# Layer 1's products of a two-layer graph convolution made between the layers instead of in slots of layer 0, and three pairs of PSUM banks for the sums

## The chip, the cores and the metric

The kernel runs on one core of a Trainium2 chip. The metric is the device time of one execution in microseconds, the median of the runs. The engines are TensorE (PE; its weight loads are shown as PEld), VectorE (DVE), ScalarE (ACT), GpSimd (POOL) and SyncE (SP). DMAs are issued from the queues of SP, ACT and POOL.

## What is computed

Two layers of a relational graph convolution over 12,500 nodes with 128 features and 200,000 edges of 8 relations, sorted by destination; then a residual and a layer norm.

```python
def _rgcn_conv(x, src, dst, et, basis, comp, root, bias):
    W = jnp.einsum('rb,bio->rio', comp, basis)
    xw = jnp.einsum('ni,rio->nro', x, W)
    msgs = xw[src, et]
    seg = dst * N_REL + et
    summed = jax.ops.segment_sum(msgs, seg, num_segments=N_NODES * N_REL)
    cnt = jax.ops.segment_sum(jnp.ones((msgs.shape[0],), x.dtype), seg, num_segments=N_NODES * N_REL)
    mean = summed / jnp.maximum(cnt, 1.0)[:, None]
    agg = mean.reshape(N_NODES, N_REL, HIDDEN).sum(axis=1)
    return agg + x @ root + bias
h = x
for l in range(N_LAYERS):
    h_new = jax.nn.relu(_rgcn_conv(h, src, dst, edge_type, basis[l], comp[l], root[l], bias[l]))
    h = h_new + h
x = _layernorm(x + h, axis=-1)
```

## The kernel before, in words

Node features are kept transposed in SBUF (`hT`, 128 features by nodes), and so are the sums (`aggT`). A *window* is 128 nodes; there are 98. A *tile* is 128 edges; there are 1563.

**Products.** For each window, TensorE multiplies `hT` by the 128x1024 weights of the 8 relations, in two halves of 512 columns (`multiply`, L717). ScalarE copies each half from PSUM into one of six buffers (`keep_product`, L588), and SP stores 512 KB to `products` in HBM (`store_products`, L502). For layer 0 this is done for all 98 windows before the first gather; the six buffers lie in the ring that the gathers write later. In the same time VectorE and POOL make the tables that say which tile goes to which window, how edges are counted, and so on.

**The gathers.** POOL fetches, tile by tile, 128 rows of `products` by index (`gather`, L405) into a ring of 100 tiles. It waits for `landed`, which SP raises (`pass_on`, L520) when gathers have arrived and, once the ring has gone round, when ScalarE has used the tile that lies in the slot.

**The sums.** They go in 208 batches of 8 steps (`over_batches`). ScalarE multiplies each gathered tile by one over the count (`weigh_batch`, L623), VectorE makes one-hot matrices (`four_steps`, L1008), TensorE multiplies the two (`scatter`, L796), and VectorE adds the result to the window's columns of `aggT` (`add_step`, L1018). The results lie in pairs of PSUM banks: two pairs (`PB = 2`, banks 0 to 3).

**The slots.** Since the edges are sorted by destination, windows are complete one after another. A schedule made on the chip (`slots`, L964 to L989, sent through `slot_col`) has 202 slots; each holds a window that is complete by then, or a dummy. 128 slots lie in layer 0's batches (three after every sixth batch, later two after each), and 74 come after its last batch (`last_slots`). In a slot VectorE makes the new values of the window (`new_nodes`, L1036 and L1037), TensorE makes layer 1's two products and the root product (`multiply_slots`, L811 and L815, banks 4 to 6), ScalarE copies them, starts the sums of layer 1 in `aggT` (`keep_slots`, L637 and L640) and issues the store itself (L643). Before the first gather of layer 1, POOL waits until as many slots have landed as hold all the windows (L431 to L436); ScalarE goes through all 74 late slots before its first tile of layer 1.

**The end.** After layer 1's last addition VectorE (L1065) and POOL (L451, L455) make the new node values in chunks of 512 nodes, TensorE turns them and adds `x` (L831, L832), and the layer norm follows.

Each engine works through its own instructions in the order of the code and waits on semaphores. The order on VectorE between the layers is: the additions of the last batch, then `last_slots`. POOL's queue before layer 0 holds, in this order: the tables by step (L368 to L371), the two reads for the slots (L373, L375) behind a wait for those tables, 13 gathers by row of `nodes_by_tile` (L382), the stores of indices and counts, 13 gathers of counts (L397), the store of `slot_col` (L402), and then the gathers of layer 0.

Of the kernel before, what the change touches and what calls it, by code (L numbers as in the profile page):

```python
# [10 lines left out]
P = 128  # L11
# [5 lines left out]
def build(nc, x, xT, srcT, src_tail, etT, et_tail, dst_ends, dst, et, basisP, compP, root, bias, out):  # L17
# [38 lines left out]
    SLOT_BUFS = 3  # L56
    SPARSE = 192
    DENSE = 2
    assert SPARSE % UNROLL == 0 and SPARSE < BATCHES
    TURNS = SPARSE // UNROLL  # L60
    slot_batch = [b for b in range(UNROLL - 1, SPARSE, UNROLL) for _ in range(SLOT_BUFS)] + [b for b in range(SPARSE, BATCHES) for _ in range(DENSE)]
    IN_LOOP = len(slot_batch)
    DUMMY = WINDOWS
    COMPLETE_AT_LEAST = [min(WINDOWS, max(0, b * BATCH - (TILES - 1))) for b in slot_batch]
    SLOTS = max([WINDOWS] + [i + 1 + WINDOWS - c for i, c in enumerate(COMPLETE_AT_LEAST)])
    assert SLOTS > IN_LOOP and BATCHES * BATCH - (TILES - 1) >= WINDOWS
    NODES = (WINDOWS + SLOT_BUFS) * WIN
# [16 lines left out]
    products = [nc.dram_tensor(f"products{n}", ((N, NODES)[n] * RELS, H), F32).ap() for n in range(LAYERS)]  # L84
    slot_col = nc.dram_tensor("slot_col", (SLOTS + 1, 1), I32).ap()
# [6 lines left out]
    with ExitStack() as ctx:  # L92
# [6 lines left out]
        hT = sb("hT", [P, NODES])  # L99
        aggT = sb("aggT", [P, NODES + WIN])  # L100
        hnew = sb("hnew", [P, SLOT_BUFS, WIN])
# [45 lines left out]
        PB = 2  # L147
# [32 lines left out]
        at += 2 * TILES  # L180
        complete_i = ring[0:1, at:at + IN_LOOP].bitcast(I32)
        slots = ring[0:1, at + IN_LOOP:at + IN_LOOP + 5 * SLOTS].rearrange("a (k j) -> a k j", k=5)
        at += IN_LOOP + 5 * SLOTS
        slot_i = ring[0:1, at:at + SLOTS + 1].bitcast(I32)
        need = ring[0:1, at + SLOTS + 1:at + SLOTS + 2]
        assert at + SLOTS + 2 <= RING * P
        slot_stage = [S[:, 0, :], S[:, 1, :], third[:]]
# [27 lines left out]
        cols_in, slots_ready, slots_out = sem("cols_in"), sem("slots_ready"), sem("slots_out")  # L215
        h_made, slot_landed = sem("h_made"), sem("slot_landed")
# [47 lines left out]
        def over_batches(eng, body, slots_of=None):  # L264

            for b in range(UNROLL):
                body(b, b, b >= 2)
                if slots_of and b == UNROLL - 1:
                    slots_of(b, 0, SLOT_BUFS)
            turns = (SPARSE if slots_of else BATCHES) // UNROLL  # L270
            with eng.Fori(1, turns) as i:
                for u in range(UNROLL):
                    body(i * UNROLL + u, u, True)
                    if slots_of and u == UNROLL - 1:
                        slots_of(i * UNROLL + u, i * SLOT_BUFS, SLOT_BUFS, i)
            for b in range(turns * UNROLL, BATCHES):
                body(b, b % UNROLL, True)
                if slots_of:
                    slots_of(b, slot_batch.index(b), DENSE)

        def last_slots(slots_of):

            for j in range(IN_LOOP, SLOTS, BATCH):
                slots_of(BATCHES, j, min(BATCH, SLOTS - j))

        def buffer_of(first, k, turn):

            return (k, turn) if turn is not None else ((first + k) % SLOT_BUFS, (first + k) // SLOT_BUFS)

        def slot_columns(engine, j, n):  # L290
            _, cols = nc.values_load_multi_w_load_instructions(  # L291
                slot_col[bass.ds(j, n), :].rearrange("s a -> a s"), engines=[engine],
                min_val=0, max_val=(DUMMY + SLOT_BUFS - 1) * WIN, skip_runtime_bounds_check_because=TRUE_BY_SCHEDULE)
            return cols
# [25 lines left out]
        T_BANKS = (4, 5, 6, 7)  # L320
        MIX_AT = 56
        def variance(dve, v, c, link):
# [27 lines left out]
        def _(pool):  # L350
# [16 lines left out]
            with nc.allow_non_contiguous_dma(reason="tables by step"):  # L367
# [91 lines left out]
        def _(sp):  # L459
# [73 lines left out]
            for L in layers:  # L533
                if L.n == 0:
                    store_products(L)
# [302 lines left out]
        def _(dve):  # L838
# [201 lines left out]
            for L in layers:  # L1040
# [18 lines left out]
                if L.n == 0:  # L1059
                    last_slots(new_nodes)  # L1060
# [49 lines left out]
```

## Time and profile before

| | us |
|---|---|
| median of the runs (4277.73 to 4278.94) | 4278.3 |
| the profiled execution | 4275.36 |
| its span, first to last instruction | 4273.4 |
| before the first gather of layer 0 | 235.8 |
| layer 0, first gather to the end of its last | 1953.2 |
| layer 1, first gather to the end of its last | 1984.3 |
| after the last gather | 69.0 |

Busy time over the span: PE 2265.4 us (53%), DVE 1745.4 us (41%), ACT 1512.7 us (35%), POOL 3048.6 us (71%). The TensorE clock is given as a share of 2.4 GHz, so 0.50 is its lower level, 1.2 GHz; its mean over the span was 0.649. The runs lie within 0.03% of each other, and the profiled execution 0.07% below their median. A row of a group gives its instructions, their busy time and mean, and the idle time just before them with what ended it; idle time of an engine costs something only where the end of the span hangs on it.

### The profile page before, as it was taken

Reading aid. Unit: us, or ns where it says so; the run is one execution under the profiler, and the core shown is the slowest. Engines: PE = TensorE matmul, PEld = TensorE weight load, DVE = VectorE, ACT = ScalarE, POOL = GpSimd, SP = SyncE. Lnnn points to the kernel's source line nnn. Section 1 sums busy time; section 2 is a strip of 40 time slices with the busy share of each in tenths; the row PEclk is TensorE's granted clock in tenths of the full one; section 3 lists DMA queues with packets and bytes.
Section 4 is the critical chain, followed back from the end, with each engine's and each line's share of the span. In section 5 each row is a group of like instructions: output and inputs, shape, how many; then the busy total and the mean of one; then the engine's idle time right before and its main releaser. Section 6 shows DMA issues by size and latency. Waiting matters only on the chain.

```text
span 4273.4 us, 56365 instructions
## 1 busy us (share of the span) xinstructions
PE 2265.4 (53%) x8837; PEld 1711.6 (40%) x8837; DVE 1745.4 (41%) x5052; ACT 1512.7 (35%) x4297; POOL 3048.6 (71%) x3198
## 2 busy tenths in 40 slices
PE   7875555555454454555689665444444443334436
PEld 3344443434333343344444454333333333333336
DVE  5833433333333443333442454333333333333336
ACT  4553333333333333333456432222222222222225
POOL 0467777777777777777757577777777777777775
PEclk9985666666666666666799755555555555555557
DMA  8832222222222222222458222222222222222224
GB/s 284 292 121 73 77 82 83 82 83 82 82 82 73 77 82 82 83 82 83 136 193 296 92 53 53 53 53 53 53 53 53 53 53 53 53 53 53 53 53 140
DMA packets 184754, 394.30 MB, mean 92 GB/s; under 512 B 66489, under 2 KB 93845, under 8 KB 184288
## 3 DMA queue, kind: packets, MB, share of 16 engines
q0 software_dynamic: 101472, 209.20, 19.4%
q10 hardware_dynamic: 45602, 120.83, 7.5%
q1 hardware_dynamic: 37614, 63.57, 4.3%
q8 instruction: 19, 0.31, 0.0%
q14 instruction: 47, 0.39, 0.0%
HBM read 227.19 MB, written 166.98 MB: 92 GB/s over the span
## 4 chain that ended last, share of the span: by engine, by line
POOL 52%; issue 35%; PE 7%; DMA 3%; DVE 1%; ACT 1%; ACTq 1%; POOLq 0%; DVEq 0%; SPq 0%
POOL ring L405 52%; PE bank L717 4%; PE bank L811 3%; DMA ring<-products,idx 1%; DMA products<-ring 1%; DMA banded<-third 0%; DVE aggT L1018 0%; DMA W<-banded 0%; POOLq L421 0%; DVE W L331 0%; PE bank L815 0%; DMA products<-third 0%; ACTq L291 0%; DMA onehot<-x 0%; ACT S L637 0%
## 5 line engine op out<-in xcount | busy, mean ns | idle before, releaser
L405 POOL DMA_INDIRECT ring<-products,idx x3000 | 2833.8, 945 | 985.4 <-issue 908.5
L796 PE MATMUL bank<-onehot,rows 128*128 128x128 f32 x6656 | 1486.8, 402 | 1691.6 <-ACT rows L623 1542.4
L796 PEld LDWEIGHTS bank<-onehot,rows 128*128 128x128 f32 x6656 | 1323.0, 299 | 1849.3 <-issue 1441.6
L623 ACT ACTIVATE rows<-ring,relnorm 128x128 f32 x3328 | 1042.7, 389 | 2364.7 <-SPq L520 1822.6
L1018 DVE TENSOR_TENSOR aggT<-aggT,bank 128x128 f32 x3328 | 952.1, 286 | 1179.4 <-PE bank L796 830.3
L1008 DVE TENSOR_TENSOR onehot<-bank,relnorm 128x512 f32<-128x512 f32 x832 | 572.6, 688 | 1008.6 <-issue 822.4
L811 PE MATMUL bank<-W,hnew 128*128 128x512 f32 x808 | 499.7, 751 | 252.4 <-ACT S L637 231.9
L811 PEld LDWEIGHTS bank<-W,hnew 128*128 128x128 f32 x808 | 176.4, 242 | 401.7 <-ACT S L637 261.2
L637 ACT ACTIVATE S<-bank 128x512 f32<-128x512 f32 x270 | 155.7, 595 | 194.0 <-PE bank L811 128.0
L717 PE MATMUL bank<-W,hT 128*128 128x512 f32 x392 | 176.5, 611 | 41.4 <-DMA W<-banded 24.6
L1036 DVE SCALAR_TENSOR_TENSOR hnew<-aggT,hT 128x128 f32 x202 | 58.8, 291 | 243.2 <-ACT aggT L640 136.2
L588 ACT ACTIVATE ring<-bank 128x512 f32<-128x512 f32 x196 | 116.3, 597 | 105.2 <-PE bank L717 85.1
L405 POOL DMA_INDIRECT ring<-products,idx_rest x126 | 119.2, 946 | 38.4 <-issue 38.4
L815 PEld LDWEIGHTS bank<-hnew,rootW 128*128 128x128 f32 x404 | 89.5, 222 | 124.5 <-issue 124.5
L717 PEld LDWEIGHTS bank<-W,hT 128*128 128x128 f32 x392 | 75.9, 196 | 137.9 <-issue 91.1
L637 ACT ACTIVATE third<-bank 128x512 f32<-128x512 f32 x134 | 78.8, 596 | 59.4 <-PE bank L811 55.9
L815 PE MATMUL bank<-hnew,rootW 128*128 128x128 f32 x404 | 86.1, 298 | 0.0
L368 POOL DMA_DIRECT2D tile_step<-sched_i x1 | 0.9, 896 | 113.6 <-DVEq L959 113.6
L640 ACT ACTIVATE aggT<-bank,biasT 128x128 f32 x202 | 73.7, 365 | 0.0
L1037 DVE SCALAR_TENSOR_TENSOR hT<-aggT,hT x202 | 57.5, 285 | 0.2
L831 PE MATMUL bank<-ident,hT 128*128 128x128 f32 x196 | 40.0, 287 | 6.6 <-DVE hT L1065 4.0
L382 POOL DMA_INDIRECT S<-nodes_by_tile,idxg x13 | 39.0, 2997 | 4.5 <-issue 3.3
(149 smaller groups left out, 496.3 us busy)
## 6 DMA issues: line engine op xcount, KB each, us to landing
products<-S ACTq DMA_DIRECT2D x135, 512.0 KB
products<-ring SPq DMA_DIRECT2D x97, 512.0 KB, 4.3
ring<-products,idx POOLq DMA_INDIRECT x3000
products<-third ACTq DMA_DIRECT2D x67, 512.0 KB
onehot<-x ACTq DMA_DIRECT2D x24, 256.0 KB, 3.7
out<-S SPq DMA_DIRECT2D x24, 256.0 KB, 3.6
ring<-products,idx_rest POOLq DMA_INDIRECT x126
hT<-xT ACTq DMA_DIRECT2D x1, 1770.0 KB, 17.5
```

The lines of the kernel that those rows point to most:

```text
L405: g.indirect_dma_start(out=ring[0:R, slot * P:(slot + 1) * P], out_offset=None, in_=products[L.n], in_offset=bass.IndirectOffsetOnAxis(ap= ...
L588: s.activation(stage[0:n, i % STAGES, half * 512:(half + 1) * 512], bank[T_BANKS[j % len(T_BANKS)]][0:n, :], ACT.Copy).then_inc(L.staged, 1)
L623: s.activation(rows[0:R, u % 2 * BATCH + k, :], ring[0:R, bass.ds(v[2 * k + 1], P)], ACT.Copy, scale=relnorm[0:R, 1, bass.ds(b * BATCH + k ...
L637: s.activation(slot_stage[q][:, half * 512:(half + 1) * 512], bank[4 + half][:], ACT.Copy).then_inc(L.staged, 1)
L640: s.activation(aggT[:, bass.ds(cols[k], WIN)], bank[6][:, 0:WIN], ACT.Identity, bias=biasT[:, L.n:L.n + 1]).then_inc(L.agg_ready, 1)
L717: t.matmul(bank[banks[j % len(banks)]][0:w.stop - w.start, :], hT[:, w], W[:, L.n, half * 512:(half + 1) * 512], start=True, stop=True).th ...
L796: last = t.matmul(bank[2 * (u % PB) + k // 4][:, k % 4 * P:(k % 4 + 1) * P], rows[0:R, at, :], onehot[0:R, at, :], start=True, stop=True)
L811: t.matmul(bank[4 + half][:], hnew[:, q], W[:, 1, half * 512:(half + 1) * 512], start=True, stop=True).then_inc(L.multiplied, 1)
L815: t.matmul(bank[6][:, 0:WIN], rootW[:, 1, :], hnew[:, q], start=True, stop=True).then_inc(L.root_made, 1)
L1008: v.tensor_tensor(onehot[0:R, at:at + 4, :], seg_psum[0:R].unsqueeze(1).to_broadcast([R, 4, P]), keys, ALU.is_equal).then_inc(L.onehots, 1)
L1018: v.tensor_tensor(to, to, bank[2 * (u % PB) + k // 4][:, k % 4 * P:(k % 4 + 1) * P], ALU.add).then_inc(L.added, 1)
L1036: v.scalar_tensor_tensor(hnew[:, q], aggT[:, w], 0.0, hT[:, w], ALU.max, ALU.add)
```

## The change

Layer 1's products are made as layer 0's are: for all 98 windows at once, after layer 0's last addition.

- The slots go, with their schedule, their buffers, `slot_col`, `hnew`, and the dummy windows; on POOL's queue the wait for the tables, the two reads for the slots and the store of `slot_col` go with them.
- After layer 0's last addition VectorE makes the new node values in chunks of 512 nodes. TensorE waits for each chunk and makes the products of its four windows, ScalarE copies them to the six buffers in the ring, and SP stores them. The products of layer 1 go round six PSUM banks, those of layer 0 round four as before.
- After all of layer 1's products TensorE makes the root products in chunks of 512 nodes, and ScalarE starts the sums from them, as before layer 0.
- POOL's first gather of layer 1 waits for all of layer 1's stores, as in layer 0.
- The sums of both layers use three pairs of banks (`PB = 3`, banks 0 to 5).

```diff
-        PB = 2
+        PB = 3
...
-        T_BANKS = (4, 5, 6, 7)
         MIX_AT = 56
+        T_BANKS = ((4, 5, 6, 7), (0, 1, 2, 3, 4, 5))
...
                 g.dma_start(step_col.rearrange("(g p) a -> p (g a)", p=P), scol[:]).then_inc(tables_out, 16)
-                pool.wait_ge(tables_out, 48)
-                g.dma_start(complete_i[:, 0:TURNS], step_col[0:SPARSE * BATCH, :].rearrange(
-                    "(t s) a -> a t s", s=UNROLL * BATCH)[:, :, (UNROLL - 1) * BATCH]).then_inc(cols_in, 16)
-                g.dma_start(complete_i[:, TURNS:TURNS + BATCHES - SPARSE],
-                            step_col.rearrange("(b s) a -> a b s", s=BATCH)[:, SPARSE:BATCHES, 0]).then_inc(cols_in, 16)
 
...
-
-            pool.wait_ge(slots_ready, 1)
-            g.dma_start(slot_col.rearrange("(a j) c -> a (j c)", a=1), slot_i).then_inc(slots_out, 16)
...
             for L in layers:
-                if L.n == 0:
-                    pool.wait_ge(slots_out, 16)
-                    for q in range(STAGES):
-                        pool.wait_ge(L.stored[q], 16 * stored_count(q))
-                else:
-                    pool.wait_ge(layers[0].weighted, BATCHES * BATCH)
-                    _, needed = nc.values_load_multi_w_load_instructions(
-                        slot_col[SLOTS:SLOTS + 1, :].rearrange("s a -> a s"), engines=[mybir.EngineType.Pool],
-                        min_val=1, max_val=SLOTS, skip_runtime_bounds_check_because=TRUE_BY_SCHEDULE)
-                    pool.wait_ge(slot_landed, needed[0] & COUNT_BITS)
-                    pool.nop(nofuse=True)
+                for q in range(STAGES):
+                    pool.wait_ge(L.stored[q], 16 * stored_count(q))
                 turn(L, 0)
...
-                    if i == IDX_AT:
+                    if L.n == 0 and i == IDX_AT:
...
             for L in layers:
-                if L.n == 0:
-                    store_products(L)
+                store_products(L)
                 turn(L, 0, first=True)
...
-                                 bank[T_BANKS[j % len(T_BANKS)]][0:n, :], ACT.Copy).then_inc(L.staged, 1)
+                                 bank[T_BANKS[L.n][j % len(T_BANKS[L.n])]][0:n, :], ACT.Copy).then_inc(L.staged, 1)
...
-            def keep_slots(b, first, n, known=None):
...
-                        s.activation(slot_stage[q][:, half * 512:(half + 1) * 512], bank[4 + half][:], ACT.Copy
-                                     ).then_inc(L.staged, 1)
...
-            act.wait_ge(tables_out, 48)
-            act.wait_ge(slots_out, 16)
-            L = layers[0]
...
-            last_slots(keep_slots)
-            for j in range(SLOTS, SLOTS + SLOT_BUFS):
-                act.wait_ge(layers[1].stored[j % SLOT_BUFS], 16 * (j // SLOT_BUFS))
-                act.sem_inc(slot_landed, 1)
-            over_batches(act, lambda b, u, late: weigh_batch(layers[1], b, u, late))
+            for L in layers:
+                if L.n == 0:
+                    act.wait_ge(tables_out, 48)
+                else:
+                    for i in range(NODE_TILES):
+                        keep_product(L, i)
+                    for c in range(CHUNKS):
+                        start_agg(L, c)
+                over_batches(act, lambda b, u, late: weigh_batch(L, b, u, late))
...
-                w, banks = tile_nodes_of(i), T_BANKS
+                w, banks = tile_nodes_of(i), T_BANKS[L.n]
...
-            def multiply_slots(b, first, n, known=None):
...
-                    pe.wait_ge(h_made, j + 1)
-                    for half in range(2):
-                        if late:
-                            pe.wait_ge(L.staged, j * 2 - 1 + half)
-                        t.matmul(bank[4 + half][:], hnew[:, q], W[:, 1, half * 512:(half + 1) * 512],
-                                 start=True, stop=True).then_inc(L.multiplied, 1)
...
-            pe.wait_ge(layers[0].agg_ready, CHUNKS)
-            pe.wait_ge(w_kept[1], 16 * BANDS)
-            pe.wait_ge(table_kept, GROUPS)
-            over_batches(pe, lambda b, u, late: scatter(layers[0], b, u), multiply_slots)
-            last_slots(multiply_slots)
-            pe.wait_ge(layers[0].added, BATCHES * BATCH)
-            over_batches(pe, lambda b, u, late: scatter(layers[1], b, u))
+            for L in layers:
+                if L.n == 1:
+                    for i in range(NODE_TILES):
+                        if i % (CH // P) == 0:
+                            wait_made(pe, layers[0], i // (CH // P))
+                        if i == 0:
+                            pe.wait_ge(w_kept[1], 16 * BANDS)
+                        multiply(L, i)
+                    pe.wait_ge(L.staged, 2 * NODE_TILES)
+                    for c in range(CHUNKS):
+                        root_product(L, c)
+                pe.wait_ge(L.agg_ready, CHUNKS)
+                over_batches(pe, lambda b, u, late: scatter(L, b, u))
...
-            dve.wait_ge(slots_out, 16)
...
-            def new_nodes(b, first, n, known=None):
...
-                    v.scalar_tensor_tensor(hnew[:, q], aggT[:, w], 0.0, hT[:, w], ALU.max, ALU.add)
-                    v.scalar_tensor_tensor(hT[:, w], aggT[:, w], 0.0, hT[:, w], ALU.max, ALU.add).then_inc(h_made, 1)
...
             AFTER = 1
             for L in layers:
                 def body(b, u, late):
...
-                        dve.wait_ge(L.agg_ready, CHUNKS if L.n == 0 else SLOTS)
+                        dve.wait_ge(L.agg_ready, CHUNKS)
...
-                over_batches(dve, body, new_nodes if L.n == 0 else None)
+                over_batches(dve, body)
...
                 dve.wait_ge(L.added, BATCHES * BATCH)
-                if L.n == 0:
-                    last_slots(new_nodes)
-            L = layers[1]
-            for c in range(CHUNKS + 4):
-                if c < CHUNKS and not by_pool(L, c):
-                    w = nodes(c)
-                    v.scalar_tensor_tensor(hT[:, w], aggT[:, w], 0.0, hT[:, w], ALU.max, ALU.add).then_inc(L.made, 1)
-                if 2 <= c < CHUNKS + 2:
-                    variance(dve, v, c - 2, link)
-                if c >= 4:
-                    factors(dve, v, c - 4, link)
+                for c in range(CHUNKS + 4):
+                    if c < CHUNKS and not by_pool(L, c):
+                        w = nodes(c)
+                        v.scalar_tensor_tensor(hT[:, w], aggT[:, w], 0.0, hT[:, w], ALU.max, ALU.add).then_inc(L.made, 1)
+                    if L.n == 1 and 2 <= c < CHUNKS + 2:
+                        variance(dve, v, c - 2, link)
+                    if L.n == 1 and c >= 4:
+                        factors(dve, v, c - 4, link)
```

## Rows read from the trace of the kernel before

Times are microseconds from the start of the span. `x85` counts recorded instructions; SPq and ACTq are the queues that issue DMAs.

**Rows 1.** The chain that ended last, shares of the span by engine (the page's part 4).

```profile
POOL 52%; issue 35%; PE 7%; DMA 3%; DVE 1%; ACT 1%; ACTq 1%; POOLq 0%; DVEq 0%; SPq 0%
```

**Rows 2.** Waits: engine, line, waited for: us in total, times, longest us.

```profile
ACT rows L623 <- SPq L520: 1822.6, 446, 5.2
...
PE bank L796 <- DVE aggT L1018: 7.4, 4, 3.9
```

**Rows 3.** POOL's timeline: start us, duration, engine, line, what [idle before <-releaser].

```profile
235.82 0.99 POOL L405 DMA_INDIRECT ring<-products,idx  x1 [8.13 <-DMA products<-ring]
...
2188.11 0.94 POOL L405 DMA_INDIRECT ring<-products,idx_rest  x1 [0.30 <-issue]
2220.14 0.94 POOL L405 DMA_INDIRECT ring<-products,idx  x1 [31.09 <-ACTq L634]
...
2344.25 0.94 POOL L405 DMA_INDIRECT ring<-products,idx  x1 [0.30 <-issue]
2378.31 0.94 POOL L405 DMA_INDIRECT ring<-products,idx  x1 [33.12 <-SPq L520]
...
4203.48 0.94 POOL L405 DMA_INDIRECT ring<-products,idx_rest  x1 [0.30 <-issue]
```

**Rows 4.** ScalarE's timeline where the slots end.

```profile
2370.92 0.34 ACTq L643 DMA_DIRECT2D products<-S  x1
2375.88 2.44 ACT L623 ACTIVATE rows<-ring,relnorm 128x128 f32 x8 [4.85 <-issue]
```

**Rows 5.** Timeline at the end of layer 1's sums, VectorE and TensorE.

```profile
4213.86 1.71 DVE L1065 SCALAR_TENSOR_TENSOR hT<-aggT,hT 128x512 f32<-128x512 f32 x2
...
4214.61 0.80 PE L831 MATMUL bank<-ident,hT 128*128 128x128 f32 x2 [4.02 <-DVE hT L1065]
```

**Rows 6.** Layer 0's products: TensorE's timeline, and their group (page, part 5).

```profile
194.77 36.64 PE L717 MATMUL bank<-W,hT 128*128 128x512 f32 x85
...
L717 PE MATMUL bank<-W,hT 128*128 128x512 f32 x392 | 176.5, 611 | 41.4 <-DMA W<-banded 24.6
```

**Rows 7.** Stretches: busy us (instructions) of PE, PEld, DVE, ACT, POOL; PEclk, DMA share, GB/s.

```profile
2500.00:3000.00 500.00, 228.20 (x931) 201.15 (x932) 206.23 (x591) 143.02 (x457) 377.91 (x401) 0.53 0.21 53
...
4218.00:4220.00 2.00, 1.74 (x10) 1.44 (x10) 1.27 (x8) 0.23 (x1) 2.00 (x2) 0.62 0.00 0
4220.00:4222.00 2.00, 2.00 (x20) 2.00 (x20) 0.86 (x4) 0.07 (x1) 2.00 (x3) 1.00 0.43 132
160.00:175.00 15.00, 14.46 (x29) 6.41 (x30) 14.82 (x6) 9.93 (x18) 13.78 (x5) 0.85 0.74 280
190.00:205.00 15.00, 15.00 (x36) 6.65 (x35) 3.93 (x13) 10.30 (x19) 2.79 (x3) 1.00 1.01 366
```

**Rows 8.** Timeline before layer 0: ScalarE's and TensorE's stops, POOL's wait.

```profile
139.16 2.06 ACT L588 ACTIVATE ring<-bank 128x512 f32<-128x512 f32 x4 [10.85 <-DMA products<-ring]
139.21 0.55 POOL L373 DMA_DIRECT2D ring<-step_col  x1 [18.45 <-DMA step_col<-scol]
...
139.81 3.78 PE L717 MATMUL bank<-W,hT 128*128 128x512 f32 x4 [8.70 <-ACT ring L588]
...
160.54 5.63 PE L717 MATMUL bank<-W,hT 128*128 128x512 f32 x8 [8.11 <-ACT ring L588]
```

**Rows 9.** TensorE's timeline: layer 0's root products.

```profile
238.21 23.36 PE L723 MATMUL bank<-hT,rootW 128*128 128x512 f32 x50
```

**Rows 10.** VectorE's groups from 236 to 2189 us: the slots' additions.

```profile
L1036 DVE SCALAR_TENSOR_TENSOR hnew<-aggT,hT 128x128 f32 x124 | 35.9, 289 | 122.1 <-issue 93.8 <-ACT aggT L640 18.3 <-DVE aggT L1018 9.9
L1037 DVE SCALAR_TENSOR_TENSOR hT<-aggT,hT x124 | 35.2, 284 | 0.1
```

**Rows 11.** Groups: POOL's gathers before layer 0, and VectorE's scans.

```profile
L382 POOL DMA_INDIRECT S<-nodes_by_tile,idxg x13 | 39.0, 2997 | 4.5 <-issue 3.3 <-DMA S<-nodes_by_tile,idxg 1.1
...
L935 DVE TENSOR_TENSOR_SCAN aggT<-aggT,rows 125x1600 f32<-125x1600 f32 x8 | 28.4, 3552 | 0.3
...
L397 POOL DMA_INDIRECT aggT<-counts,idxg x13 | 12.4, 952 | 24.8 <-DMA aggT<-counts,idxg 16.1 <-DMA counts<-rows 7.5 <-issue 1.2
```

More of the change, by code:

```diff
@@ L55, in build @@
     UNROLL = 6
[L56 to L67, printed above, removed]
     def width(c):
@@ L83, in build @@
     counts = nc.dram_tensor("counts", (TILES, R), F32).ap()
-    products = [nc.dram_tensor(f"products{n}", ((N, NODES)[n] * RELS, H), F32).ap() for n in range(LAYERS)]
-    slot_col = nc.dram_tensor("slot_col", (SLOTS + 1, 1), I32).ap()
+    products = [nc.dram_tensor(f"products{n}", (N * RELS, H), F32).ap() for n in range(LAYERS)]
     idxT = nc.dram_tensor("idxT", (R, TILES), I32).ap()
@@ L179, in build @@
         et_all = ring[:, at + TILES:at + 2 * TILES].bitcast(I32)
[L180 to L187, printed above, removed]
+        assert at + 2 * TILES <= RING * P
         at = 0
@@ L262, in stores, with over_batches @@
             return sum(moves(c) for c in range(k, upto, 4))
-        def over_batches(eng, body, slots_of=None):
+        def over_batches(eng, body):
             for b in range(UNROLL):
                 body(b, b, b >= 2)
-                if slots_of and b == UNROLL - 1:
-                    slots_of(b, 0, SLOT_BUFS)
-            turns = (SPARSE if slots_of else BATCHES) // UNROLL
+            turns = BATCHES // UNROLL
             with eng.Fori(1, turns) as i:
@@ L273, in over_batches @@
                     body(i * UNROLL + u, u, True)
-                    if slots_of and u == UNROLL - 1:
-                        slots_of(i * UNROLL + u, i * SLOT_BUFS, SLOT_BUFS, i)
             for b in range(turns * UNROLL, BATCHES):
                 body(b, b % UNROLL, True)
[L278 to L294, printed above, removed]
         def by_pool(L, c):
@@ L646, in _ @@
-            act.wait_ge(tables_out, 48)
-            act.wait_ge(slots_out, 16)
-            L = layers[0]
-            for b in range(2 * UNROLL):
-                weigh_batch(L, b, b, b >= 2)
-                if b == UNROLL:
-                    keep_slots(b - 1, 0, SLOT_BUFS)
-            with act.Fori(2, SPARSE // UNROLL) as i:
-                for u in range(UNROLL):
-                    weigh_batch(L, i * UNROLL + u, u, True)
-                    if u == 0:
-                        keep_slots(i * UNROLL - 1, (i - 1) * SLOT_BUFS, SLOT_BUFS, i - 1)
@@ L1023, in columns @@
                     step_col[bass.ds(b * BATCH, BATCH), :].rearrange("s a -> a s"), engines=[mybir.EngineType.DVE],
-                    min_val=0, max_val=NODES, skip_runtime_bounds_check_because=TRUE_BY_SCHEDULE)
+                    min_val=0, max_val=WINDOWS * WIN, skip_runtime_bounds_check_because=TRUE_BY_SCHEDULE)
                 return cols
-            def new_nodes(b, first, n, known=None):
-                cols = slot_columns(mybir.EngineType.DVE, first, n)
-                dve.wait_ge(layers[0].added, b * BATCH)
-                for k in range(n):
-                    j, (q, turn) = first + k, buffer_of(first, k, known)
-                    if known is not None or j >= SLOT_BUFS:
-                        dve.wait_ge(layers[1].agg_ready, j - (SLOT_BUFS - 1))
-                    w = bass.ds(cols[k], WIN)
-                    v.scalar_tensor_tensor(hnew[:, q], aggT[:, w], 0.0, hT[:, w], ALU.max, ALU.add)
-                    v.scalar_tensor_tensor(hT[:, w], aggT[:, w], 0.0, hT[:, w], ALU.max, ALU.add).then_inc(h_made, 1)
             AFTER = 1
```

64 lines of the change are left out of this document (3 added, 61 removed).

## The prediction

> **What bounds the kernel now.** I read the chain that ended last first. It is POOL for 52% of the span and "issue" for 35%; PE has 7% [rows 1]. POOL's part is the gather of line L405, 0.94 us each, and the issue nearly all the 0.30 us between two of them [rows 3]. So the span is a row of 3126 gathers, 1563 a layer, and whatever else is done costs time only where it keeps POOL from its next gather. The waits say the same of the engines behind POOL: ScalarE's weighing waited 1822.6 us for SP's report of landed gathers, while TensorE waited for VectorE's sums 7.4 us in all [rows 2].
>
> Then I read POOL's timeline for the places where the row breaks [rows 3]. In the 1563 gathers of layer 0 there is no break: from 235.82 to 2188.11 us it is 1952.29 us for 1562 steps, 1.2499 us each. Between the layers are two breaks and no more: 31.09 us of idle time before the first gather of layer 1 at 2220.14, and 33.12 us before 2378.31, after its hundredth gather. From there to 4203.48 it is 1462 steps of 1.2484 us, without slots.
>
> The first break is the wait for the last real slots. The second comes from the 74 slots left over when layer 0 is done: ScalarE works through them in program order, issues the last store at 2370.92 and weighs its first tile of layer 1 at 2375.88 [rows 4]. The ring holds 100 tiles, so POOL stops after 100 gathers until ScalarE has freed some. Together the seam between the layers costs 32.03 us (2188.11 to 2220.14, start to start) and 32.81 us (34.06 less one ordinary step), **64.8 us**.
>
> **The change: the slots leave layer 0.** The slots' 202 rounds of products, copies, sums, stores and additions go. Those inside layer 0's gathers lay beside POOL's row, which shows no break there; what they may have cost is in the step alone: 1.2499 against 1.2484 us, 1562 x 0.00146 = 2.3 us. The first 100 gathers of layer 1, beside the left-over slots, took 124.11/99 = 1.2536 us a step, 0.5 us more than at 1.2484. I take both as gains, **2.8 us**.
>
> **The new seam.** Now POOL waits for all 98 stores of layer 1's products, and the first product waits for the last addition of layer 0, because VectorE makes the new node values only after that. Start to start, from layer 0's last gather to layer 1's first:
> - Drain. The end of layer 1 shows it: last gather at 4203.48, VectorE makes the first chunks of 512 nodes at 4213.86, TensorE starts on them at 4214.61 [rows 3, 5]: 11.1 us. The same code ends layer 0 once the slots are gone.
> - Products. 98 tiles, two products of 512 columns each, each recorded as two instructions: 392 [rows 6]. With nothing in their way 85 of them took 36.64 us, 0.431 us each, so 169.0 us. VectorE's 25 chunks take 0.86 us each (1.71 for two [rows 5]) and one feeds four tiles, 6.9 us of products: hidden from the second on. ScalarE's copies and SP's stores kept up with this pace in layer 0.
> - Clock. TensorE comes out of layer 0 at the lower clock. When it began its dense work at 4214.61 the granted clock was 0.62 in the mean of 4218 to 4220 and 1.00 after, which puts some 4.9 us at the lower level (1.2 GHz); after the stop that ended at 160.54 it was 0.85 over 15 us, 4.5 us at the lower level [rows 7, 8]. Half of that is lost: 2.4 us.
> - Last store. In layer 0, from the last product's end (194.77 + 36.64 = 231.41) to the first gather at 235.82 [rows 3, 6]: 4.4 us.
>
> Sum 11.1 + 169.0 + 2.4 + 4.4 = **186.9 us**, against 64.8: 122.1 more. The 25 root products (23.36 us in layer 0 [rows 9]) and the start of the sums come after the first gather in the code; the ring covers 100 x 1.25 = 125 us, so they are free, and the second break is gone. If that cover failed, they would cost what exceeds 125 us. The new waits hold up nothing else: behind TensorE's wait for the chunks are only layer 1's products, roots and sums; on SP's queue the 98 stores stand behind layer 0's last report and the index loads, ahead of reports on gathers that cannot have begun; behind POOL's wait is the first gather, and that is the seam itself.
>
> **Three pairs of banks.** TensorE may run one batch further ahead of VectorE. It waited 7.4 us for VectorE's sums in the whole span [rows 2], none of it in POOL's way: 0, at most 0.3 us of the drain. In layer 1's products six banks in place of four change nothing, since TensorE itself set the pace with four.
>
> **Before layer 0.** VectorE's slot table goes (20 short instructions after the pair counts); the first gather waits for the products' stores, 8.13 us [rows 3], and not for the tables. On POOL's queue the wait for step_col goes (until 139.21), so the 13 gathers of nodes_by_tile begin some 18 us earlier, beside the small table writes. At just that time ScalarE waited 10.85 us for a store of products and TensorE stood 8.70 us; another stop of TensorE, 8.11 us, ended at 160.54 [rows 8]. The trace does not show what the moved gathers do to these: from -8.7 us (the first stop goes) to +8.1 (one more like the second). I take 0, as the small writes, the likely cause of the first stop, stay where they are. The three queue entries removed from POOL (two reads, one store of slot_col) have no waiter left.
>
> **Total.** 122.1 - 2.8 = +119.3 us. The profiled execution took 4275.36 us (span 4273.4 and 2.0 around it), so it would take 4394.7; the median of the runs shown is 4278.3, 2.9 above, so I forecast 4278.3 + 119.3 = **4397.6 us**.
>
> **Rivals.**
> - *The stores set the pace of the products.* 12,500 x 1024 products of 4 bytes are 51.2 MB, in 169 us 303 GB/s. In layer 0 the whole traffic was 366 GB/s at 190 to 205 us with TensorE busy throughout, and 280 GB/s at 160 to 175 [rows 7]. If 280 were the most, 183 us instead of 169: 4412. Against it: no other traffic runs in the seam, and the window at 280 holds TensorE's own slow start.
> - *POOL was held up by VectorE's slot work.* Layer 0's stretch has 124 + 124 recorded additions that read two tiles in SBUF, 35.9 + 35.2 us [rows 10]. Had each held POOL's row for its length, layer 0 would gain 71 us instead of 2.3: 4329. Against it: the step is 1.2499 us with them and 1.2484 without. The Trainium skill has this rule ("SBUF — State Buffer", section "Who interferes with whom": a VectorE instruction with two SBUF inputs contends with a GpSimd instruction that reads SBUF). The trace agrees with it before layer 0, where POOL's gathers took 2997 ns beside scans of 3552 ns and 952 ns elsewhere [rows 11], but not in the loop.
> - *Not slower:* the loop itself gets faster with three pairs of banks and no slots. To pay for the seam the step must fall by 119.3/3124 = 38 ns in both layers, to 1.21 us; from there on it is 4278 or less. Against it: layer 1 runs without slots at 1.2484 us with its engines waiting for gathers, and the step is 0.94 us of POOL's own work and 0.30 us of issue [rows 3], neither of which the change touches.
> - *The clock stays at its lower level through the products:* twice the time, 4397.6 + 169.0 - 2.4 = 4564. Against it: 1.00 at 190 to 205 us under the same instructions [rows 7].
> - *The change does not do what it says:* the products start chunk by chunk before layer 0 is done, or most are hidden. The order on VectorE, additions first and then the chunks, excludes it; up to 11 us (the drain) could go: 4387.
>
> **How the numbers follow.** The forecast has 0.84, with the open sizes before layer 0 in it; the stores' pace 0.07; the port 0.03; the loop getting faster 0.02; the clock 0.01; an earlier start 0.03. The range reaches down by the first stop (8.7) and some 3 us of the drain, to 4386, and up by the slower stores, to 4413. A measurement of this kernel can tell about 0.2%, 8.6 us: faster 0.01, same 0.02, slower 0.97.
>
> **What would show it.** The profile after should have one break in POOL's row of about 186 us at the seam and none after 100 gathers; steps of 1.248 us in both layers; 392 + 392 product instructions, those of layer 1 at 0.43 us with the clock at 1.00 but for the first 5 us; layer 0 at layer 1's clock, near 0.53 [rows 7]; the first gather within 9 us of 235.8. It is wrong if the step in layer 0 falls below 1.24, if TensorE waits for copies or stores in the seam, or if the start of the gathers moves by more than 9 us.

## The result, and the profile after

The changed kernel takes **4403.3 us** (median of 8 runs, 4398.7 to 4409.2), the kernel before 4279.0 us beside it: a ratio of 1.0289, 95% interval 1.0278 to 1.0300, or 124 us more. The forecast was 4397.6 us, with a range of 4386 to 4413, and 119.3 us more than before. The profiled execution took 4402.99 us, with a span of 4400.2 us.

The chain that ended last, shares of the span by engine, after:

```profile
POOL 55%; issue 32%; PE 8%; DMA 2%; DVE 1%; ACT 0%; POOLq 0%; ACTq 0%; DVEq 0%; SPq 0%
```

POOL's row still sets the end, as in [rows 1]: its gathers and "issue" have 87% of the chain in both kernels. Between the layers the chain now is TensorE's products of layer 1 in one piece of 171.3 us (PE: 8%, 7% before). Why 3% of the span went from "issue" to POOL's own time is not shown.

POOL's timeline after: the first gather of layer 0, the last, the first of layer 1, the last. Columns as in [rows 3].

```profile
239.51 0.94 POOL L353 DMA_INDIRECT ring<-products,idx  x1 [14.47 <-DMA products<-ring]
...
2189.82 0.94 POOL L353 DMA_INDIRECT ring<-products,idx_rest  x1 [0.30 <-issue]
2376.59 0.94 POOL L353 DMA_INDIRECT ring<-products,idx  x1 [185.82 <-DMA products<-ring]
...
4326.71 0.94 POOL L353 DMA_INDIRECT ring<-products,idx_rest  x1 [0.30 <-issue]
```

One break of 186.77 us, start to start, has taken the place of two of 32.03 and 32.81 us. There is no break after the hundredth gather of layer 1: within the layers no two gathers start more than 1.26 us apart. The steps: layer 0 (2189.82 - 239.51)/1562 = 1.2486 us, layer 1 (4326.71 - 2376.59)/1562 = 1.2485 us.

TensorE's timeline in the seam: layer 1's products (L622) and its root products (L628).

```profile
2201.03 171.25 PE L622 MATMUL bank<-W,hT 128*128 128x512 f32 x392 [3.72 <-DVE hT L914]
2372.96 23.47 PE L628 MATMUL bank<-hT,rootW 128*128 128x512 f32 x50 [0.68 <-ACT ring L526]
```

All 392 product instructions run without a pause, 171.25 us. VectorE's chunks, ScalarE's copies and SP's stores kept TensorE waiting nowhere after its first product. The root products end at 2396.4, 20 us after the first gather of layer 1, well inside the 125 us that the ring covers.

Stretches of after, with the columns of [rows 7]: one of layer 0, then the seam.

```profile
500.00:1000.00 500.00, 203.12 (x851) 179.53 (x849) 186.66 (x533) 133.17 (x424) 377.83 (x402) 0.55 0.21 53
...
2200.00:2210.00 10.00, 8.97 (x15) 3.96 (x16) 9.97 (x18) 3.58 (x6) 0.00 (x0) 0.67 0.24 96
2210.00:2300.00 90.00, 90.00 (x211) 39.79 (x210) 6.30 (x12) 62.68 (x105) 0.00 (x0) 1.00 0.76 305
2300.00:2376.00 76.00, 75.32 (x176) 32.84 (x175) 0.00 (x0) 52.05 (x88) 0.00 (x0) 1.00 0.76 301
```

Layer 0 now runs at layer 1's mean clock (0.55; 0.54 from 2500 to 3000 us of this kernel, 0.53 in [rows 7]). In the seam the clock is 0.67 in the first ten microseconds and 1.00 from 2210 on, with 305 and 301 GB/s of stores.

### The profile page after: what moved, and what is told of

It reads as the page before. It is cut to its first block, busy times and chain, and to the rows that moved or that the text cites. A ratio compares the mean times of both kernels' runs of the same rounds, so it can differ in the third digit from the quotient of the medians.

```text
span 4400.2 us, 52402 instructions
## 1 busy us (share of the span) xinstructions
PE 2075.4 (47%) x8067; PEld 1647.1 (37%) x8067; DVE 1671.8 (38%) x4649; ACT 1367.3 (31%) x3912; POOL 3041.1 (69%) x3195
## 4 chain that ended last, share of the span: by engine, by line
POOL 55%; issue 32%; PE 8%; DMA 2%; DVE 1%; ACT 0%; POOLq 0%; ACTq 0%; DVEq 0%; SPq 0%
POOL ring L353 55%; PE bank L622 8%; DMA products<-ring 1%; DMA ring<-products,idx 0%; POOLq L369 0%; DMA W<-banded 0%; DMA banded<-third 0%; DVE aggT L882 0%; ACT S L590 0%; DMA onehot<-x 0%; DVE W L287 0%; PE bank L701 0%; PE bank L612 0%; ACTq L514 0%; DMA ring<-products,idx_rest 0%
## 5 line engine op out<-in xcount | busy, mean ns | idle before, releaser
L701 PE MATMUL bank<-onehot,rows 128*128 128x128 f32 x6656 | 1619.0, 426 | 2250.6 <-ACT rows L561 2205.8
L701 PEld LDWEIGHTS bank<-onehot,rows 128*128 128x128 f32 x6656 | 1425.8, 319 | 2444.1 <-issue 2299.0
L622 PE MATMUL bank<-W,hT 128*128 128x512 f32 (+1 forms) x784 | 347.6, 605 | 48.4 <-DMA W<-banded 27.2
L526 ACT ACTIVATE ring<-bank 128x512 f32<-128x512 f32 x392 | 233.3, 597 | 169.9 <-PE bank L622 149.1
L622 PEld LDWEIGHTS bank<-W,hT 128*128 128x128 f32 (+1 forms) x784 | 151.1, 194 | 240.4 <-issue 185.7
L628 PE MATMUL bank<-hT,rootW 128*128 128x512 f32 (+1 forms) x100 | 46.8, 609 | 0.7 <-ACT ring L526 0.7
L727 PE MATMUL bank<-onehot,ident 128*128 128x128 f32 x196 | 39.1, 282 | 0.0
L590 ACT ACTIVATE S<-bank,W 128x128 f32<-128x128 f32 x98 | 36.9, 476 | 4.8 <-DVE W L299 2.8
L532 ACT ACTIVATE aggT<-bank,biasT 128x512 f32<-128x512 f32 (+1 forms) x50 | 33.6, 677 | 13.7 <-PE bank L628 13.7
L829 DVE TENSOR_TENSOR_SCAN aggT<-aggT,rows 125x1600 f32<-125x1600 f32 x8 | 28.4, 3551 | 0.3
L828 DVE TENSOR_TENSOR_SCAN aggT<-aggT,rows 125x1600 f32<-125x1600 f32 x8 | 28.4, 3551 | 0.3
```

What stands on the lines that cost most here:

```text
L526: s.activation(stage[0:n, i % STAGES, half * 512:(half + 1) * 512], bank[T_BANKS[L.n][j % len(T_BANKS[L.n])]][0:n, :], ACT.Copy).then_inc( ...
L590: last = s.activation(rows_out[0:n, o, k:k + H], bank[q][0:n, k:k + H], ACT.Identity, bias=rstd[0:n, q, 2, i:i + 1], scale=rstd[0:n, q, 1, ...
L622: t.matmul(bank[banks[j % len(banks)]][0:w.stop - w.start, :], hT[:, w], W[:, L.n, half * 512:(half + 1) * 512], start=True, stop=True).th ...
L628: t.matmul(bank[c % 2][:, 0:width(c)], rootW[:, L.n, :], hT[:, c * CH:c * CH + width(c)], start=True, stop=True).then_inc(L.root_made, 1)
L701: last = t.matmul(bank[2 * (u % PB) + k // 4][:, k % 4 * P:(k % 4 + 1) * P], rows[0:R, at, :], onehot[0:R, at, :], start=True, stop=True)
L727: last = t.matmul(bank[c % NB][0:n, k:k + H], ident[0:n, 0:n], final_x[0:n, c % 4, k:k + H], start=False, stop=True)
```

## The experiments

Each kernel was run beside the kernel before on the same chip; where a difference of a few microseconds counts, kernels of one group are compared with each other.

### What sets the seam: bf16_products

```diff
-                    t.matmul(bank[banks[j % len(banks)]][0:w.stop - w.start, :], hT[:, w],
-                             W[:, L.n, half * 512:(half + 1) * 512], start=True, stop=True).then_inc(L.multiplied, 1)
+                    left, right = hT[:, w], W[:, L.n, half * 512:(half + 1) * 512]
+                    if L.n == 1:
+                        left, right = left.bitcast(BF16)[:, 1::2], right.bitcast(BF16)[:, 1::2]
+                    t.matmul(bank[banks[j % len(banks)]][0:w.stop - w.start, :], left, right,
+                             start=True, stop=True).then_inc(L.multiplied, 1)
```

> The changed kernel, but layer 1's products are made from the upper halves of the values of hT and W, read as bf16, so they lose precision; their number, copies and stores stay. My theory: TensorE's own work (171 us for 392 recorded instructions) sets the seam. With one pass in place of fp32's several, it falls until the next one sets the pace: ScalarE's copies, 196 x 0.60 us = 118 us and some 0.2 us between them, or the stores, 51.2 MB at the 366 GB/s seen before layer 0 = 140 us. The seam is then 140 to 165 us instead of 187, the time 4360 to 4380. Rival: the stores set the pace in the seam: then it stays at 183 to 187 us and the time within 4 us of the changed kernel.

Measured: 4356.6 us (two runs), 46 us below the changed kernel beside it. POOL's first gather of layer 1, then a stretch of the seam, then two waits from 2210 to 2320 us (engine, line, waited for: us in total, times, longest):

```profile
2332.34 0.94 POOL L353 DMA_INDIRECT ring<-products,idx  x1 [141.52 <-DMA products<-ring]
```

```profile
2210.00:2300.00 90.00, 72.66 (x140) 14.47 (x140) 6.22 (x11) 75.57 (x142) 0.00 (x0) 0.56 1.02 405
```

```profile
PEld bank L625 <- ACT ring L526: 74.7, 150, 1.3
...
ACT ring L526 <- DMA products<-ring: 15.1, 65, 1.3
```

The seam is 142.5 us from gather to gather instead of 187. So TensorE's products set it in the changed kernel, and the rival of the stores falls. With TensorE out of the way the stores are next: 405 GB/s with the DMA engines busy throughout (a share of 1.02), ScalarE waiting 15.1 us for stores, TensorE waiting for ScalarE. TensorE, busy for 72.66 of these 90 us, stays near its lower clock (0.56). The seam lies within what was expected (140 to 165 us), near its lower end, since the stores moved 405 GB/s and not 366. The time lies 3.4 us below its range: the seam gives 44 of the 46 us, and the rest is no more than start and end vary (below).

### What the banks are worth: two_pairs

```diff
-        PB = 3
+        PB = 2
...
-        T_BANKS = ((4, 5, 6, 7), (0, 1, 2, 3, 4, 5))
+        T_BANKS = ((4, 5, 6, 7), (0, 1, 2, 3))
```

> The changed kernel with two pairs of banks for the sums and four banks (0 to 3) for layer 1's products. My theory: neither the third pair nor the six banks are worth anything, since POOL's row sets the sums and TensorE the products: within 2 us of the changed kernel, steps of 1.2485 us, seam of 186 to 188 us. Rival: the third pair hides VectorE's additions from TensorE: without it the steps or the end of each layer get longer, by 5 us or more in all.

Measured: 4402.2 us (4400.7 to 4404.6), the changed kernel beside it 4403.0 (4402.8 to 4406.5). Seam 186.9 us, steps 1.2483 and 1.2482 us. The third pair and the six banks are worth nothing here.

### Where the other microseconds lie: after_again, before_again, wait_tables

The first and the second are the two kernels unchanged. The third puts POOL's wait back:

```diff
                 g.dma_start(step_col.rearrange("(g p) a -> p (g a)", p=P), scol[:]).then_inc(tables_out, 16)
+                pool.wait_ge(tables_out, 48)
```

> The changed kernel itself, once more, beside the two that follow. First theory: the 4 to 5 us by which it was slower than forecast lie outside POOL's row and are in part chance: the first gather of layer 0 came at 239.5 us instead of 235.8 and the end took 73.5 us after the last gather instead of 69.9. If both are chance, this profile shows the first gather anywhere between 234 and 241 and the end between 69 and 74 us; the median lies between 4398 and 4404. Rival: the moved gathers on POOL's queue set the start: then the first gather is again within 1 us of 239.5. The seam is in both 186 to 188 us from gather to gather.

> The kernel before, once more, for a second profile of its start and end. If its first profiled execution was a quick one by chance (4275.36 us, 3.7 below the median of its eight runs), this one shows a first gather later than 235.8 us, by 1 to 5 us, or an end longer than 69.9 us. If the change itself sets the start of the gathers 3 to 7 us later, this one has its first gather within 1 us of 235.8 again. The two breaks between the layers are 31 and 33 us in both.

> The changed kernel with POOL's wait for the tables by step put back, ahead of its gathers of nodes_by_tile. If these gathers, moved up by the change, lengthen the stop of ScalarE and TensorE before layer 0, the first gather of layer 0 comes back from 239.5 to about 236 us, and the median falls by 3 to 4 us against the changed kernel run beside it. If the start only varies by chance, the two are the same within 2 us and the first gathers overlap.

Measured: after_again 4403.0 us, wait_tables 4400.5 us (4399.6 to 4401.3), before_again 4280.5 us (one run). From the profiled executions, all in us:

| kernel | profiled execution | first gather | seam | second break | after the last gather's start |
|---|---|---|---|---|---|
| before | 4275.4 | 235.8 | 32.0 | 32.8 | 69.9 |
| before_again | 4280.5 | 238.0 | 32.3 | 33.4 | 72.8 |
| after | 4403.0 | 239.5 | 186.8 | none | 73.5 |
| after_again | 4406.5 | 242.7 | 186.6 | none | 75.5 |
| wait_tables | 4399.6 | 238.8 | 186.7 | none | 71.3 |
| two_pairs | 4404.6 | 240.6 | 186.9 | none | 75.4 |

POOL's timeline in before_again, the starts of its three stretches:

```profile
238.03 0.99 POOL L405 DMA_INDIRECT ring<-products,idx  x1 [7.99 <-DMA products<-ring]
...
2222.19 0.94 POOL L405 DMA_INDIRECT ring<-products,idx  x1 [31.37 <-ACTq L634]
...
2380.80 0.94 POOL L405 DMA_INDIRECT ring<-products,idx  x1 [33.73 <-SPq L520]
```

The seam repeats within 0.4 us. The start and the end vary by 2 to 3 us each between two executions of one kernel, and by 7 and 6 us over these six. The first profile of before was the quickest at both, as before_again was to tell. In after_again the first gather and the end lie beyond the ranges of its first theory, and the first gather is not within 1 us of 239.5, as its rival had it; the median is as expected. In wait_tables the median fell by 2.5 us, between its two cases.

The row itself, from the first gather of layer 0 to the last of layer 1, start to start, is 3967.7 and 3967.6 us in the two profiles of before and 4087.2 and 4086.2 us in the two of after: 119 us more, as forecast. The medians differ by 124.3 us in the first pair and by 124.5 us here (before 4278.5 beside after_again, seven runs). So some 5 us that came with the change lie ahead of the row and behind it. Since two pairs of medians give them, one quick execution does not explain them.

Where they come from is only partly known. Of the 3.7 us by which the first gather of after is later than that of before, 2.3 us are there when TensorE starts its first long row of products, before and after:

```profile
33.48 45.50 PE L717 MATMUL bank<-W,hT 128*128 128x512 f32 x100 [24.62 <-DMA W<-banded]
```

```profile
35.79 44.83 PE L622 MATMUL bank<-W,hT 128*128 128x512 f32 x100 [27.25 <-DMA W<-banded]
```

That is long before the moved gathers, which begin at 122.2 us, so they did not cause these 2.3 us. POOL's wait put back took 2.5 us off the median: its four runs lie below all four of after_again, but overlap with those of two_pairs, which lacks the wait too. Its row is 4086.3 us, so the gain lies at the start or the end, and its end is shorter (71.3 us), which the wait does not touch. That the moved gathers cost about 2 us is possible and not shown, and what lengthens the end is open.

### What the second break was: few_late

```diff
-    SLOTS = max([WINDOWS] + [i + 1 + WINDOWS - c for i, c in enumerate(COMPLETE_AT_LEAST)])
+    SLOTS = IN_LOOP + 16
```

> The kernel before with 16 slots after the last batch of layer 0 instead of 74; these edges need 129 slots in all, so 144 are enough for them, though not for any edges. My theory of the second break: POOL stops after 100 gathers because ScalarE is still busy with left-over slots; 58 fewer, at 1.98 us each, are 115 us, more than the break of 33 us. The break goes wholly, the first one stays at 31 us, and the time falls by 32 to 33 us, to about 4246. Rival: the break comes from the ring itself, or from catching up after late sums: then half of it or more stays, and the time is above 4260.

Measured: 4245.4 us (4243.1 to 4248.1), ratio to before 0.9925, interval 0.9908 to 0.9941, 33 us less. POOL's timeline at the seam:

```profile
2188.30 0.95 POOL L405 DMA_INDIRECT ring<-products,idx_rest  x1 [0.30 <-issue]
2220.03 0.94 POOL L405 DMA_INDIRECT ring<-products,idx  x1 [30.78 <-ACTq L634]
```

The first break is as before (31.7 us), the second is gone. The left-over slots were its cause, as the reading of [rows 4] had it. It also shows that of before's 64.8 us only the first 32 stay without the empty slots.

### More slots within layer 0: dense3, dense4

```diff
-    DENSE = 2
+    DENSE = 3
```

> The kernel before with three slots instead of two after each of the last 16 batches of layer 0: 62 are left over instead of 74, and any edges are still served. My theory: 12 fewer at 1.98 us take 24 us from the second break (33 to about 9 us); the added slots lie beside gathers, as TensorE has about 8 us of work in a batch of 10. The first break stays at 31 to 34 us. Time 4254 to 4259 us, below both kernels. Rival: ScalarE and TensorE fall behind in the last batches, and the first break grows by what the second loses: 4270 to 4280.

> The kernel before with four slots after each of the last 16 batches: 50 are left over. The second break goes (24 fewer slots are 47 us), but TensorE has about 9.9 us of work in a batch of 10 and ScalarE somewhat more, so they fall behind, by 0 to 20 us at the end of layer 0, which the first break shows. Time between 4246 and 4266 us. Rival: slots beside gathers cost POOL nothing at all, however many: then the first break stays at 31 us and the time is 4246.

Measured: dense3 4275.6 us (ratio 0.9991, interval 0.9981 to 1.0000), dense4 4312.6 us (ratio 1.0079, interval 1.0062 to 1.0096). Both expectations missed; dense3 landed in its rival, dense4 beyond all. POOL's first gather of layer 1 and its second break in dense3, then the first gather of layer 1 in dense4, then ScalarE's weighing in dense3:

```profile
2243.91 0.94 POOL L405 DMA_INDIRECT ring<-products,idx  x1 [52.27 <-ACTq L634]
...
2375.24 0.94 POOL L405 DMA_INDIRECT ring<-products,idx  x1 [6.47 <-SPq L520]
```

```profile
2292.21 0.94 POOL L405 DMA_INDIRECT ring<-products,idx  x1 [96.49 <-ACTq L634]
```

```profile
2189.69 2.45 ACT L623 ACTIVATE rows<-ring,relnorm 128x128 f32 x8 [2.43 <-issue]
...
2199.85 2.45 ACT L623 ACTIVATE rows<-ring,relnorm 128x128 f32 x8 [2.30 <-issue]
...
2210.08 2.44 ACT L623 ACTIVATE rows<-ring,relnorm 128x128 f32 x8 [2.31 <-issue]
```

In dense3 the second break did fall, from 33 to 6.5 us, but the first grew from 32 to 53, and in dense4 to 97. ScalarE's batches come every 10.2 us with three slots, above the 9.99 us in which POOL gathers 8 tiles: each of the three shown has 2.3 to 2.4 us of "issue" ahead of the weighing, 2.4 us of weighing, and three slots. That "issue" stands where the code loads what the schedule says of a batch (`weigh_batch`), and it was missing from the count of ScalarE's work. ScalarE is not alone in this: it waits some 1.2 us of each batch for the slots' products, and TensorE's first slot product of a batch waits 2.45 us for ScalarE's copy (at 2192.77). In the chain of dense3 from 2100 to 2244 us the slots' products (L811) have 40.1%, ScalarE's loads of a batch's values (L613) 15.7% and "issue" 11.1%. So the arrears are those of the two engines taking turns; no run takes the "issue" away, and its own part is not shown.

### A version that beats both: late_loop, late_loop_1

The 74 left-over slots become a loop of groups of three. Its count is worked out with the schedule from the same list (`last`, the windows done by each slot), one number more in `slot_col`; TensorE, VectorE and ScalarE load it.

```diff
-        def last_slots(slots_of):
-
-            for j in range(IN_LOOP, SLOTS, BATCH):
-                slots_of(BATCHES, j, min(BATCH, SLOTS - j))
...
+        def last_slots(eng, engine, slots_of):
+
+            n = late_rounds(engine)
+            with eng.Fori(0, n) as t:
+                slots_of(BATCHES, t * SLOT_BUFS + IN_LOOP, SLOT_BUFS, (t,))
+            return n
...
+            link(v.tensor_scalar(moved[:, 0:LATE - 1], last[:, IN_LOOP + SLOT_BUFS - 1:SLOTS - SLOT_BUFS:SLOT_BUFS],
+                                 float(WINDOWS), 0.0, ALU.is_lt, ALU.add, accum_out=rounds))
```

late_loop_1 is the same with `DENSE = 1`.

> The kernel before, with the 74 left-over slots made a loop over groups of three whose count the chip works out from the schedule (at least one, at most 25; one for these edges), so that any edges are served. My theory: it does what the kernel with 16 late slots did, since the second break goes as soon as fewer than 58 are left: POOL's row has only the first break, 30 to 33 us. Time 4243 to 4250 us. Rival: entering and leaving the loop, and waits on counts that are loaded first, lengthen the first break by 10 us or more: 4255 to 4265.

> The same with one slot instead of two after each of the last 16 batches of layer 0. With three a batch the first break grew to 53 us and with four to 97, so ScalarE falls behind there. My theory: with two it is already some 8 us behind (its last tile of layer 0 is weighed at 2201 us, 13 after the last gather, against 5 at the end of layer 1), and one slot a batch lets it keep up: the first break falls to 22 to 26 us, the time to 4236 to 4243. Rival: with two nothing was late, and the break is only drain, slots and their landing: 30 to 33 us, time as in the run beside it.

Measured: late_loop 4252.0 us (ratio 0.9934, interval 0.9918 to 0.9951), late_loop_1 **4241.2 us** (ratio 0.9911, interval 0.9894 to 0.9927). POOL's first gather of layer 1 in each, then ScalarE's weighing in late_loop_1:

```profile
2230.92 0.94 POOL L418 DMA_INDIRECT ring<-products,idx  x1 [35.07 <-ACTq L680]
```

```profile
2216.48 0.94 POOL L418 DMA_INDIRECT ring<-products,idx  x1 [25.22 <-ACTq L680]
```

```profile
2177.72 1.28 ACT L636 ACTIVATE rows<-ring,relnorm 128x128 f32 x4 [3.17 <-SPq L533]
2183.00 1.28 ACT L636 ACTIVATE rows<-ring,relnorm 128x128 f32 x4 [4.01 <-SPq L533]
...
2189.23 2.44 ACT L636 ACTIVATE rows<-ring,relnorm 128x128 f32 x8 [3.74 <-SPq L533]
```

The second break is gone in both. The first is 36.0 us in late_loop, 3 us above the end of its range, so the loop is not quite free; its time lies between the two expectations. With one slot a batch it is 26.2 us, 0.2 above its range, and ScalarE waits for gathers (SPq) again in the last batches: it keeps up. Its last tiles of layer 0 are weighed from 2195.2 us on, 4.9 us after the last gather's start, and in late_loop from 2206.9 on, 12.0 us after. So with two slots a batch it was behind, as expected.

### POOL beside VectorE: extra_adds, extra_scan

```diff
-                v.tensor_tensor(to, to, bank[2 * (u % PB) + k // 4][:, k % 4 * P:(k % 4 + 1) * P],
-                                ALU.add).then_inc(L.added, 1)
+                v.tensor_tensor(to, to, bank[2 * (u % PB) + k // 4][:, k % 4 * P:(k % 4 + 1) * P], ALU.add)
+                v.scalar_tensor_tensor(S[:, 0, 0:P], relnorm[:, 0, 0:P], 0.0, relnorm[:, 1, 0:P],
+                                       ALU.max, ALU.add).then_inc(L.added, 1)
```

and, in the other kernel, after each batch:

```diff
+                        if k == 7:
+                            v.tensor_tensor_scan(S[:, :, :].rearrange("p a c -> p (a c)")[:, 0:1600], relnorm[:, 0, 0:1600],
+                                                 relnorm[:, 1, 0:1600], 0.0, ALU.mult, ALU.add)
```

> The changed kernel with one more VectorE instruction after each addition of a sum, of the form of the slots' (scalar_tensor_tensor, 128x128, both tensor inputs in SBUF), its result unused: 3328 of them at 0.29 us, 950 us of VectorE's time beside POOL's gathers. My theory: POOL's step does not feel them: 1.248 to 1.250 us, time within 6 us of 4403. Rival, the shared port: each holds POOL's row for up to its length, so the step grows to between 1.35 and 1.55 us, the time to between 4720 and 5350.

> The changed kernel with a scan over 1600 elements (two inputs in SBUF, as those beside POOL's slow gathers before layer 0, 3.55 us) after each batch of sums in both layers, its result unused: 414 of them, 1470 us of VectorE's time. If it was these scans that made POOL's gathers before layer 0 take 2.75 to 3.0 us instead of 0.95, a gather beside a scan takes 2 us longer here too, and the time grows by 414 x 2 = 830 us or more, to 5200 or above. If it was something else there (another form of VectorE's, or the gather's own target), the step stays at 1.25 us, and the time within 20 us of 4403, since VectorE has 3.7 + 3.6 us of work in a batch of 10.

Measured: extra_adds 4414.0 us, extra_scan 5423.4 us (one run each). The groups of extra_adds: the added instruction, and POOL's gathers.

```profile
L883 DVE SCALAR_TENSOR_TENSOR S<-relnorm 128x128 f32<-128x128 f32 x3328 | 944.6, 284 | 0.0
```

```profile
L353 POOL DMA_INDIRECT ring<-products,idx x3000 | 2841.1, 947 | 1115.4 <-issue 903.0 <-DMA products<-ring 202.0 <-SPq L459 10.4
```

And of extra_scan: POOL's gathers, and a piece of its timeline.

```profile
L353 POOL DMA_INDIRECT ring<-products,idx x3000 | 3810.6, 1270 | 1112.6 <-issue 906.6 <-DMA products<-ring 199.3 <-SPq L459 6.7
```

```profile
1006.84 0.95 POOL L353 DMA_INDIRECT ring<-products,idx  x1 [0.30 <-issue]
1007.20 3.48 DVE L906 TENSOR_TENSOR_SCAN S<-relnorm 128x1600 f32<-128x1600 f32 x1
1008.10 3.34 POOL L353 DMA_INDIRECT ring<-products,idx  x1 [0.30 <-issue]
...
1011.74 0.94 POOL L353 DMA_INDIRECT ring<-products,idx  x1 [0.30 <-issue]
```

945 us of short additions left the gathers at 947 ns on the mean, against 944; the step of layer 0 is 1.2516 us, 3 ns above after's, 10 us over both layers. So step and time both lie a little above the theory's ranges (1.250 us, 4409 us), and the steps account for it, not start and end; the rival's 1.35 us is far off. The additions are nearly free for POOL, not wholly. A scan is another matter: the gather that starts at 1008.10, during the scan, lasts until 1011.44, 0.76 us after the scan's end, 3.34 us instead of 0.94. With 416 scans the kernel is 1020 us longer, 2.5 us for each, the first of the two cases expected.

## Why the prediction was right, point by point

- *The drain*, 11.1 us: 2189.82 to 2201.03, 11.2 us.
- *The products with the slow start*, 169.0 + 2.4 = 171.4 us: 171.25 us, and bf16_products shows that it is TensorE's time and not the stores'.
- *The last store*, 4.4 us: 2372.28 to 2376.59, 4.3 us. The whole seam: 186.8 us against 186.9. These terms came out one by one, so the sum of the seam is not luck.
- *What went*: 64.8 us of breaks, confirmed by before_again (65.7) and, for the second, by few_late. One cause was named incompletely: the first break, "the wait for the last real slots", was partly arrears of ScalarE and TensorE. By late_loop beside late_loop_1, which differ in the slots a batch alone, they are some 10 us (36.0 against 26.2); late_loop_1 is 5.6 us below few_late's 31.7 even with the cost of its loop.
- *Layer 0's step without slots*: forecast 1.2484 us, measured 1.2486; a gain of 2.0 us, not the 71 us that the rival of the shared port would have given.
- *The roots and the ring*: no second break, as forecast.
- *The three pairs of banks*, forecast 0: two_pairs, 0.8 us apart with overlapping ranges.
- *The step that was off*: "before layer 0", taken as 0 with a range of -8.7 to +8.1. The measured first gather is 3.7 us later in the first pair of profiles, and the tail after the last gather, which the sum took as unchanged without a word, 3.6 us longer. Part of both is the quick first execution of before. But the medians, 124.3 us apart and not 119.3, show that some 5 us of start and end did come with the change; 2.5 us of them may be POOL's missing wait, and for the rest no run shows a cause. The moved gathers did begin 18.4 us earlier, but in this profile no further stop of TensorE came of it: its two stops lasted 9.6 and 7.8 us, against 8.7 and 8.1 before. The range took these 5 us in by what it allowed for other causes, a further stop (8.1 us) and slower stores; that much is luck.

The rivals: the stores' pace fell by bf16_products, the clock by 1.00 from 2210 us on, the faster loop by two_pairs and by the steps, the earlier start by the timeline. For the shared port, the Trainium skill ("SBUF — State Buffer", section "Who interferes with whom") has a VectorE instruction with two SBUF inputs contend with a GpSimd instruction that reads SBUF. The runs agree with it for scans of 1600 elements (2.5 us for each of 416) and hardly for additions of 128 columns (10 us for 945 us of them). What separates the two, length or the kind of instruction, no run here tells.

## What to carry to other kernels

Where one engine's row of equal steps sets the time, list the breaks in that row and price each from the rows around it; work beside the row is nearly free until an engine falls behind, and then its price appears at the next seam, as with the third slot of a batch. Work that holds the row's own instructions, as the scans did, is not free at all. Moving hidden work into such a seam costs its full length on the engine that does it: here 98 windows' products, 171 us. Slots that are there only for the worst case are worth a loop whose count the chip works out, since they held the row for 33 us after the work was done.

## What was not expected of the hardware

- A gather that began during a scan of 1600 elements ended only after it: 3.34 us instead of 0.94. Before layer 0 scans of the same length run on VectorE from 138.7 to 186.6 us, and POOL's gathers of L382, from 140.6 to 183.7 us, average 2997 ns [rows 11].
- With 6 buffers of 512 KB the stores reached 405 GB/s over 90 us, above the 366 seen before layer 0.
- With three slots a batch, ScalarE spent 2.3 to 2.4 us of a batch on "issue" before its weighing, as much as on the weighing itself.
